# RWKV-style recurrence of a five-layer model: the second lane runs half an iteration behind the first

### What does this kernel compute?

```python
h = tok(x)                                   # table lookup, small MLP, layernorm
h = h + attn0(layernorm(h))                  # the recurrence (below): the change acts here
h = h + ffn0(layernorm(h))                   # 8 experts, top 2
h = h + attn1(layernorm(h))                  # windows of 64 tokens
h = h + ffn1(layernorm(h))                   # gates from a graph attention over 262,144 edges, 4 experts

# attn0, for each token, S a 64x64 state
def step(S, inp):
    r_t, dec_t, k_t, v_t, kk_t, a_t = inp
    b_t = kk_t * a_t
    sa = einsum('bvk,bk->bv', S, -kk_t)
    S = S * dec_t[:, None, :] + sa[:, :, None] * b_t[:, None, :] + v_t[:, :, None] * k_t[:, None, :]
    o_t = einsum('bvk,bk->bv', S, r_t)
    return (S, o_t)
# r, k, v, w, a, g: projections of x and its shifted copy, w, a, g through tanh / sigmoid and a second matrix
# o: group norm, + bonus, * g, @ W_o
# ffn1's gates
src, dst = edges + self loops; e = leaky_relu(a_src[src] + a_dst[dst])
alpha = softmax of e over the edges of one dst;  agg = segment_sum(h[src] * alpha, dst)
```

### What does the change do?

Each engine's body becomes a generator `lane(l,i,lo,hi,shift)`, which yields before every step the time at which the step stands in a table, and `together` always resumes the generator whose time is lowest. Lane 1 gets a shift of 46.0 in a period of 92.3. A loop body holds lane 0's iteration i, the second half of lane 1's iteration i-1 and the first half of lane 1's iteration i; half an iteration stands alone before the loop and half after it, in each run. The steps, their waits and their buffers are the same. A `burst` stands after a `yield`, so its sorting steps are issued when lane 0's generator is resumed for its next step; they are issued by lane 0 alone, as often as before.

```diff
+PE_AT=[8.2,12.7,15.7,17.4,20.7,21.7,23.4,33.3,36.4,37.9,39.7,41.9,43.8,45.7,47.6,49.5,51.4,52.9,54.4,56.3,57.9,59.2,61.0,63.3,65.6,67.4,68.5,69.0,69.6,70.8,71.9,72.6,73.8,74.9,75.6,76.8,79.5,88.0,90.3]
+ACT_AT=[8.8,13.1,15.4,16.3,17.9,19.2,19.9,20.6,21.2,21.8,23.9,26.0,26.6,27.2,33.9,36.8,38.1,46.3,50.2,53.3,56.9,58.4,59.6,61.7,67.8,68.9,71.1,74.1,77.2,79.2,81.1,82.8,83.2,88.4]
+DVE_AT=[0.5,16.9,18.3,19.8,20.7,21.2,21.8,22.5,26.4,27.2,27.9,28.5,29.2,29.8,30.5,31.2,31.8,40.4,42.7,44.3,45.3,46.0,48.1,51.9,54.8,64.0,66.3,69.9,72.9,75.9,77.6,78.7,79.6,83.3,84.0,84.7,85.3,86.0,86.7,90.8]
+PERIOD=92.3; LAG=46.0
+def halfway(at): return sum(t+LAG<PERIOD for t in at)
+def together(*lanes):
+    due=[[next(lane),k,lane] for k,lane in enumerate(lanes)]
+    while due:
+        first=min(due); first[0]=next(first[2],None)
+        if first[0] is None: due.remove(first)
...
-            def it(i):
+            def lane(l,i,lo=0,hi=len(PE_STEPS),shift=0.0):
+                at=[0]; B=L[l]
+                yield PE_AT[lo]+shift
                 def step(fn):
-                    for l in range(LANES):
-                        B=L[l]
-                        r=fn(l,B,lambda *n: wait(l,i,*n))
-                        r.then_inc(B.pe,1)
+                    k=at[0]; at[0]+=1
+                    if lo<=k<hi: fn(l,B,lambda *n: wait(l,i,*n)).then_inc(B.pe,1)
+                    return PE_AT[min(max(k+1,lo),len(PE_AT)-1)]+shift
...
-                step(xg)
+                yield step(xg)
...
-                with pe.Fori(i0,i1) as i:
-                    it(i)
+                together(lane(0,i0),lane(1,i0,0,HALF,LAG))
+                with pe.Fori(i0+1,i1) as i:
+                    together(lane(0,i),lane(1,i-1,HALF,len(PE_STEPS),LAG-PERIOD),lane(1,i,0,HALF,LAG))
+                together(lane(1,i1-1,HALF,len(PE_STEPS),LAG-PERIOD))
...
                 def burst(k):
-                    if i<ITA: steps_of(REC_AT[i][k])
+                    if i<ITA and l==0: steps_of(REC_AT[i][k])
...
-                step(oneh); burst(0)
-                step(lambda B,l:V.tensor_scalar(B.sg[:,:,:],B.sg[:,:,:],0.5,0.5,ALU.mult,ALU.add),"act:sgt")
+                yield step(oneh); burst(0)
+                yield step(lambda B,l:V.tensor_scalar(B.sg[:,:,:],B.sg[:,:,:],0.5,0.5,ALU.mult,ALU.add),"act:sgt")
```

More of the change, by code:

```diff
@@ L523, in proj @@
                     return r
-                step(proj)
+                yield step(proj)
                 def glin(l,B,w):
@@ L527, in glin @@
                     return r
-                step(glin)
+                yield step(glin)
                 def zz(l,B,w):
@@ L531, in zz @@
                     mm(B.ps[1][:,0:T],lora[:,0,:],B.th[:,:]); return mm(B.ps[1][:,T:2*T],lora[:,1,:],B.za[:,:])
-                step(zz)
+                yield step(zz)
                 def ss(l,B,w):
@@ L535, in ss @@
                     return mm(B.ps[2][:,0:T],onesblk[:,:],B.sq[:,:])
-                step(ss)
+                yield step(ss)
                 def vtok(l,B,w):
@@ L540, in vtok @@
                     return r
-                step(vtok)
+                yield step(vtok)
                 def gtk(l,B,w):
@@ L547, in gtk @@
                     return r
-                step(gtk)
+                yield step(gtk)
                 def each(o,a,b,l,B):
@@ L558, in BKt @@
                     return each(lambda c:B.ps[1][:,T+c*D:T+(c+1)*D],lambda c:B.K[:,c*D:(c+1)*D],lambda c:idh,l,B)
-                step(BKt)
+                yield step(BKt)
                 def At(l,B,w):
@@ L562, in At @@
                     return each(lambda c:B.ps[3][:,c*D:(c+1)*D],lambda c:B.AR[:,c,0,:],lambda c:idh,l,B)
-                step(At)
+                yield step(At)
                 def bon(l,B,w):
@@ L569, in bon @@
                     return r
-                step(bon)
+                yield step(bon)
                 def G1(l,B,w):
@@ L573, in G1 @@
                     return each(lambda c:B.ps[0][:,c*P:(c+1)*P],lambda c:B.B[:,c*D:(c+1)*D],lambda c:B.AR[:,c,:,:].rearrange("p a b -> p (a b)"),l,B)
-                step(G1)
+                yield step(G1)
                 def G2(l,B,w):
@@ L577, in G2 @@
                     return each(lambda c:B.ps[2][:,c*P:(c+1)*P],lambda c:B.K[:,c*D:(c+1)*D],lambda c:B.AR[:,c,:,:].rearrange("p a b -> p (a b)"),l,B)
-                step(G2)
+                yield step(G2)
                 def Lm(l,B,w):
@@ L581, in Lm @@
                     return each(lambda c:B.ps[1][:,c*D:(c+1)*D],lambda c:B.AR[:,c,0,:],lambda c:B.B[:,c*D:(c+1)*D],l,B)
-                step(Lm)
+                yield step(Lm)
                 def p2(l,B,w):
@@ L586, in p2 @@
                     return each(lambda c:B.ps[3][:,T+c*D:T+(c+1)*D],lambda c:B.lo[:,0,c,:],lambda c:B.g1[:,c,0,:],l,B)
-                step(p2)
+                yield step(p2)
                 def x2(l,B,w):
@@ L590, in x2 @@
                     return each(lambda c:B.ps[0][:,c*D:(c+1)*D],lambda c:B.pp[:,0,c,:],lambda c:B.dta[:,c,:],l,B)
-                step(x2)
+                yield step(x2)
                 def p4(l,B,w):
@@ L595, in p4 @@
                     return each(lambda c:B.ps[2][:,T+c*D:T+(c+1)*D],lambda c:B.pp[:,0,c,:],lambda c:B.pp[:,1,c,:],l,B)
-                step(p4)
+                yield step(p4)
                 def x4(l,B,w):
@@ L599, in x4 @@
                     return each(lambda c:B.ps[0][:,T+c*D:T+(c+1)*D],lambda c:B.p4[:,0,c,:],lambda c:B.dtb[:,c,:],l,B)
-                step(x4)
+                yield step(x4)
                 def p8(l,B,w):
@@ L603, in p8 @@
                     return each(lambda c:B.ps[1][:,c*D:(c+1)*D],lambda c:B.p4[:,1,c,:],lambda c:B.p4[:,0,c,:],l,B)
-                step(p8)
+                yield step(p8)
                 def x8(l,B,w):
@@ L607, in x8 @@
                     return each(lambda c:B.ps[1][:,T+c*D:T+(c+1)*D],lambda c:B.p8[:,c,:],lambda c:B.dta[:,c,:],l,B)
-                step(x8)
+                yield step(x8)
                 def EE(l,B,w):
@@ L619, in E2 @@
                     return each(lambda c:B.ps[0][:,T+c*D:T+(c+1)*D],lambda c:B.EE[:,0,c,:],lambda c:B.EE[:,1,c,:],l,B)
-                step(E2)
+                yield step(E2)
                 f2=lambda t: (lambda c: t[:,c,:,:].rearrange("p a b -> p (a b)"))
@@ L624, in Z0 @@
                     return each(lambda c:B.ps[2][:,c*P:(c+1)*P],lambda c:B.dtb[:,c,:],f2(B.YA),l,B)
-                step(Z0)
+                yield step(Z0)
                 def Z1(l,B,w):
@@ L628, in Z1 @@
                     return each(lambda c:B.ps[1][:,c*P:(c+1)*P],lambda c:B.E2[:,c,:],f2(B.Z0),l,B)
-                step(Z1)
+                yield step(Z1)
                 def Wf(l,B,w):
@@ L632, in Wf @@
                     return each(lambda c:B.ps[3][:,c*P:(c+1)*P],lambda c:B.EE[:,1,c,:],f2(B.Z1),l,B)
-                step(Wf)
+                yield step(Wf)
                 def W1T(l,B,w):
@@ L636, in W1T @@
                     return each(lambda c:B.ps[0][:,c*D:(c+1)*D],lambda c:B.Wy[:,c,1,:],lambda c:idh,l,B)
-                step(W1T)
+                yield step(W1T)
                 uu=lambda B,c: (B.Wy[:,0,0,:] if c==0 else B.U[:,c,:])
@@ L644, in U @@
                             return r
-                        step(U)
+                        yield step(U)
                     if c<3:
@@ L654, in Sp @@
                             return r
-                        step(Sp)
+                        yield step(Sp)
                     def Oc(l,B,w):
@@ L663, in Oc @@
                         return r
-                    step(Oc)
+                    yield step(Oc)
                 def h0(l,B,w):
@@ L669, in h0 @@
                     return r
-                step(h0)
+                yield step(h0)
                 def yT(l,B,w):
@@ L673, in yT @@
                     return each(lambda c:B.ps[2][:,T+c*D:T+(c+1)*D],lambda c:B.oc[:,c,:],lambda c:idh,l,B)
-                step(yT)
+                yield step(yT)
                 def wof(l,B,w):
@@ L847, in _, with lane @@
             for l in range(LANES): act.dma_start(L[l].tk[:,:],xr[l:l+1,:].broadcast_to((P,512))).then_inc(L[l].ld,16)
-            def it(i):
+            def lane(l,i,lo=0,hi=len(ACT_STEPS),shift=0.0):
+                at=[0]
+                yield ACT_AT[lo]+shift
                 def step(fn,*need):
-                    for l in range(LANES):
+                    k=at[0]; at[0]+=1
+                    if lo<=k<hi:
                         wait(l,i,*need)
                         fn(L[l]).then_inc(L[l].act,1)
-                for l in range(LANES):
+                    return ACT_AT[min(max(k+1,lo),len(ACT_AT)-1)]+shift
+                if lo==0:
@@ L860, in it @@
[L860 to L877, removed]
@@ L884, in it @@
[L884 to L889, removed]
+                yield step(lambda B:A.copy(B.x.rearrange("p h t -> p (h t)"),B.ps[0][:,:]),"pe:xg")
@@ new lines, in lane @@
+                yield step(lambda B:A.activation(B.th[:,:],B.ps[1][:,0:T],ACT.Tanh),"pe:proj")
```

(97 more changed lines are left out.)

38 lines of the change are left out of this document (7 added, 31 removed).

### Where does the old version spend its time?

The page is one execution under the profiler, slowest core; times in us unless marked ns, Lnnn a source line. Parts: engine busy times, 40 slices in busy tenths (PEclk is TensorE's granted clock), DMA queues, the critical chain, the costliest instruction groups (busy, mean ns, idle before and its releaser), DMA issues.

```text
span 5134.1 us, 73647 instructions
## 1 busy us (share of the span) xinstructions
PE 2645.9 (52%) x28112; PEld 1947.5 (38%) x29104; DVE 2403.9 (47%) x5226; ACT 1245.4 (24%) x2738; POOL 2766.8 (54%) x2870
## 2 busy tenths in 40 slices
PE   4666775574685677777587884022433424332000
PEld 3555664322564565665533763011222212221000
DVE  8866636678676323333446772023332432322344
ACT  2223223331443333333344442000110101100000
POOL 0000000000566377777777777777777777776773
PEclk8777887686897688888688995555555555555555
DMA  2032233372000651111162101022222212221113
GB/s 76 6 43 39 39 39 45 63 110 48 20 22 23 31 24 32 28 22 32 16 123 49 22 10 38 3 70 45 61 57 49 67 45 61 51 43 45 42 42 86
DMA packets 345120, 226.72 MB, mean 44 GB/s; under 512 B 214943, under 2 KB 302848, under 8 KB 342336
## 3 DMA queue, kind: packets, MB, share of 16 engines
q1 hardware_dynamic: 247472, 164.51, 16.2%
q0 software_dynamic: 92464, 49.28, 7.2%
q10 hardware_dynamic: 4896, 8.92, 0.7%
HBM read 136.08 MB, written 86.40 MB: 43 GB/s over the span
## 4 chain that ended last, share of the span: by engine, by line
POOL 30%; PE 27%; DVE 20%; issue 15%; DMA 4%; ACT 4%; SPq 0%; DVEq 0%; POOLq 0%; ACTq 0%
PE bank L495 26%; POOL arena L481 20%; POOL arena L491 5%; POOL edge_dst_terms L473 2%; POOL arena L451 2%; DVE arena L1072 2%; DVE arena L1071 2%; DMA arena<-sort_exchange 1%; DVE arena L1077 1%; DVE arena L1076 1%; DVE arena L1354 1%; DVE arena L1359 1%; DVE arena L1181 1%; DVE ln_stat L1183 1%; DVE ln_stat L1180 1%
## 5 line engine op out<-in xcount | busy, mean ns | idle before, releaser
L495 PE MATMUL bank<-arena 64*64 64x64 f32 (+11 forms) x25478 | 2340.1, 297 | 1625.9 <-ACT arena L972 1019.8
L495 PEld LDWEIGHTS bank<-arena 64*64 64x64 f32 (+5 forms) x25478 | 1574.3, 166 | 1752.7 <-ACT arena L972 1093.1
L481 POOL DMA_INDIRECT arena<-node_table,arena x1088 | 1030.1, 947 | 331.6 <-issue 331.6
L464 POOL DMA_INDIRECT arena<-node_table,arena x960 | 941.7, 981 | 292.6 <-issue 292.2
L451 POOL DMA_INDIRECT arena<-sorted_keys,key_block_idx x256 | 253.4, 990 | 519.2 <-DVE key_block_idx L1214 395.4
L444 POOL IOTA arena<- 128x1024 int32 x1 | 1.0, 990 | 872.0 <-DVE h_res L1159 872.0
L495 PE MATMUL bank<-ident,arena 128*128 128x128 f32 (+2 forms) x2048 | 293.8, 317 | 255.6 <-ACT arena L952 94.1
L495 PEld LDWEIGHTS bank<-ident,arena 128*128 128x128 f32 (+2 forms) x2048 | 263.3, 189 | 290.3 <-DVE arena L1360 104.8
L1414 DVE COPY arena<-arena 128x4 f32<-128x4 f32 x32 | 5.8, 182 | 643.4 <-DMA arena<-node_table,arena 642.9
L974 ACT ACTIVATE bank<-bank 128x512 f32<-128x512 f32 x32 | 18.6, 582 | 1187.2 <-DVE bank L1422 1187.2
L491 POOL DMA_INDIRECT arena<-sums_sorted,arena x256 | 261.7, 1022 | 79.1 <-issue 77.7
(11 more groups left out here) (384 smaller groups left out, 2871.9 us busy)
## 6 DMA issues: line engine op xcount, KB each, us to landing
arena<-expert_gates SPq DMA_DIRECT2D x64, 512.0 KB, 8.0
arena<-node_table,arena POOLq DMA_INDIRECT x2048, 2.4
sums_sorted<-arena SPq DMA_DIRECT2D x32, 768.0 KB, 3.3
expert_out<-arena SPq DMA_DIRECT2D x64, 256.0 KB, 2.5
arena<-expert_out SPq DMA_DIRECT2D x16, 1024.0 KB, 5.8
sort_exchange<-arena SPq DMA_DIRECT2D x14, 1024.0 KB, 3.9
early_rows<-arena POOLq DMA_DIRECT2D x15, 768.0 KB, 3.6
arena<-early_rows SPq DMA_DIRECT2D x15, 768.0 KB, 4.3
```

The lines of the kernel that those rows point to most:

```text
L464: G.indirect_dma_start(out=early_b[j%2][:,c,:],out_offset=None,in_=tbl, in_offset=bass.IndirectOffsetOnAxis(ap=gidx[:,j*CW+c:j*CW+c+1],axi ...
L481: G.indirect_dma_start(out=rch[:,j%NB,c,:],out_offset=None,in_=tbl, in_offset=bass.IndirectOffsetOnAxis(ap=gidx[:,CA+j*CW+c:CA+j*CW+c+1],a ...
L495: mm=lambda o,a,b,st=True,sp_=True: nc.tensor.matmul(o,a,b,start=st,stop=sp_,skip_group_check=True)
```

### What were the times without the change?

| | |
|---|---|
| median of 3 runs | 5142.88 us (5140.83 to 5151.86) |
| the profiled execution | 5135.82 us, its span 5134.1 us |
| TensorE busy | 2645.9 us (52%) |
| VectorE busy | 2403.9 us (47%) |
| ScalarE busy | 1245.4 us (24%) |
| GpSimd busy | 2766.8 us (54%) |
| chain that ended last, by engine | POOL 30%, PE 27%, DVE 20%, issue 15%, DMA 4%, ACT 4% |

### Faster or slower?

The edit cost 5.2% of the run time.

The kernel became slower: 5405.21 us (median of 9 runs, 5393.57 to 5418.54) against 5141.27 us (median of 10), a ratio of 1.0517 (95% interval 1.0500 to 1.0535). The profiled execution's span is 5399.6 us, against 5134.1.

The account below looks back on a forecast made before the run. The prediction took TensorE's idle at iteration ends and GpSimd's gapless work, moved only by run 0, as bounds: 80 + 25 = 105 us an iteration, run 0 882 against 843 us, so 5143 + 39 = 5182 us, range 5100 to 5255.

Parts of the forecast that it names:

- Run 1's iteration falls from 94 to 80 us, as each lane fills the other's idle TensorE time: Run 1: weaving the lanes fills part of TensorE's idle time, 80 us an iteration, between 72 busy and 94 before.
- Two thirds of 37 us of sorting is exposed, 25 us an iteration: Run 0, VectorE: bursts fall in lane 1's dense middle, exposing 25 of some 37 us of sorting an iteration.
- Run 0 takes 7.5 x 105 + 95 = 882 us: Run 0: iterations of 105 us plus lone halves at start and end, 882 us against 843 before, 39 more.
- The sort's term: Run 0's iteration: the exposed part of VectorE's sorting, put at 25 us.
- the base under it: Run 0's iteration: the 80 us estimated for a woven run 1 iteration, to which 25 us of sorting was added.
- Run 1 is not on the path that sets the end: GpSimd works without a gap to its last gathers, so whatever run 1 saves, GpSimd is no sooner free.
- The other half of the step: GpSimd's start: only a change of run 0 moves the end, one for one, here by 39 us.

### Why was the prediction wrong?

I forecast 5182 us, 39 more, in a range of 5100 to 5255; it was 5405. The direction was right, the size was not.

**The cause.** The two runs of the recurrence grew by 277 us together, run 0 by 203 and run 1 by 74, and the kernel by 264, as GpSimd had 9 us in hand (last step below). The main cause is the sort on VectorE in run 0: with the sort moved out of it, a woven run 0 took 815 us in place of 1046, so the sort costs 231 us there, where in step it costs about 94 (run 0's 843 against run 1's 749, an estimate from two runs): 137 us more. The in-step figure may be too low by up to 25 us, which would leave 112. Beside it:

- ScalarE's table loads, 8 of 1.28 us an iteration in place of 4. Taking all of them out shortened run 1 by 71.4 us woven and by 30.0 in step, run 0 by 48.1 and 3.2: 41 and 45 us more.
- The weave itself, without loads and without sort: run 1 took 751.7 us woven and 719.1 in step, 32.6 us more. Of these 14 lie in the seven iterations and 19 in the lone half iterations at the start and the end. Run 0's share was not measured by itself.

With 33 us for each run the three add up to 288 us, or 263 with the 112 for the sort, against 277.

**"Run 1's iteration falls from 94 to 80 us, as each lane fills the other's idle TensorE time": wrong, and the first cause of the miss.** It took 101.4 us, and in the middle of the run 102.4 against 92.1. The forecast needed 14 us less idle TensorE time in an iteration; it fell by 1.5 us, from 22.1 to 20.6. It was cut up instead: 135 us in 48 waits before, 126 us in 137 waits in a like stretch after. My reading is that in step a lane's steps hide the other's round trips to ScalarE and VectorE, while woven the engines work in order through a fixed mix of unrelated steps, and a ready step stands behind the other lane's unready one; in one place of run 1 a lane's Ln stood in ScalarE's order behind the other lane's copy, which waited 3.59 us for TensorE, and VectorE then idled for 6.89 us. How often that happens was not counted. What the forecast had put at nothing was the clock. The granted clock fell from 0.87 to 0.76, a mean of the 2.4 GHz and 1.2 GHz levels, and the same matmuls took 81.9 us an iteration in place of 70.1: more than the whole loss of 10.3 us. Without table loads weaving still cost 3.7 us an iteration (91.6 against 87.9), again in matmul time (76.1 against 70.7, at 0.83 against 0.87). With matmuls of zeros put into TensorE's waits the grant was 0.88 and the kernel's own matmuls took 80 us less over the kernel, but the added work ate the gain: run 1 took 852 us. What in the woven order lowers the clock was not shown. The many short waits are a likely part of it, but their number alone does not set it: over five iterations TensorE had 108 waits woven with the loads, at 0.76, and 112 without them, at 0.83. The Trainium skill (TensorE: Matmul & The Clock Gate, Part 1) says that the throttled clock is the default and activity releases it; the run with the filled waits agrees, its grant rose from 0.76 to 0.88.

**The table loads: missing from the sum.** Weaving cost run 1's iteration 10.3 us in the middle of the run with the loads and 3.7 without any, so 6.6 us go with them. They show as matmul time at the lower clock: taking the loads out gave back 5 us of TensorE's waiting an iteration both woven and in step, and in the woven order alone another 5.8 us of matmul time, at a grant of 0.83 in place of 0.76. The Trainium skill (ScalarE: Activation LUTs, "What ACT_TABLE_LOAD costs") gives 1283 ns for the load instruction, which the trace shows to the nanosecond, and (same page, "Table sets: the hidden batching unit") advises to batch calls by table set. The lanes in step did that without saying so: 4 loads an iteration served both. The change undid it.

**"Two thirds of 37 us of sorting is exposed, 25 us an iteration": about right.** Woven, run 0's iteration was 129.2 us with the sort and 100.4 without, 29 us. The mechanism was only partly the one that I named, the place of a burst just ahead of lane 0's next step: issuing bursts at once gave back 25 us of run 0. The rest, as I read it, is that VectorE has no long stretch left that neither lane needs. The VectorE timeline of the changed kernel in run 0 shows one such place (lines 1101 and 1102 are the sort's; fourteen more of them stand where the dots are):

```profile
241.00 0.42 DVE L1170 TENSOR_TENSOR arena<-bank,arena 128x256 f32<-128x256 f32 x1 [0.89 <-PE bank L509]
250.19 0.43 DVE L1146 TENSOR_SCALAR arena<-arena 128x512 f32<-128x512 f32 x1 [8.77 <-ACT arena L881]
250.53 0.69 DVE L1101 TENSOR_TENSOR arena<-arena 128x512 f32<-128x512 f32 x1
...
259.94 0.68 DVE L1102 TENSOR_TENSOR arena<-arena 128x512 f32<-128x512 f32 x1
260.65 0.69 DVE L1171 TENSOR_TENSOR arena<-bank,arena 128x512 f32<-128x512 f32 x1
```

VectorE idles 8.77 us for one lane's step, with the sort behind it in VectorE's order; then it sorts for 10.1 us, and both lanes' next steps stand behind the sort.

**"Run 0 takes 7.5 x 105 + 95 = 882 us": it took 1046.** The sort's term was 25 us an iteration and came to 29; the base under it was 80 and came to 100. The base is the term that was mis-sized most.

**"Run 1 is not on the path that sets the end": true for a gain, false for a loss.** I read GpSimd's unbroken work up to the last gathers as a shield. But its scatters for the second half of the tokens already need what comes after run 1, and before the change that was ready only 9 us before GpSimd came to it (the last term begun at 3157.7, the scatters that need it at 3167.0). With run 1 alone woven and run 0 in step, run 1 was 92 us longer than before, GpSimd waited 93 us in its scatters, and the kernel took 5210.1 us against 5141.5 (ratio 1.0143). In the full change, where run 0's delay holds GpSimd back as well, the wait is 74.5 us. That a gain in run 1 does not reach the end agrees with the kernel in step without table loads: its run 1 was 30 us shorter, its run 0 3 us, and it took 5132.6 us in one execution, 9 less. The other half of the step held: run 0's loss came through one for one, the early gathers starting 200.7 us later.

### What carries over to other kernels?

Two lanes in step already overlap: look at how many waits the idle time lies in before trying to fill it, and read the granted clock beside the idle time (0.87 to 0.76 here: 11.8 us more matmul time an iteration against 1.5 us of idle time won). A stagger on in-order engines costs what the pairing gave for nothing: a shared table load (4 more of 1.28 us here), a common idle stretch for background work (some 137 us here) and lone half iterations at the ends of each loop (19 us here). To compare the iterations of two schedules, take the first steps of one lane's iterations, from the middle of the loop: the distance over the whole run, divided by 7.5 and by 7, made two kernels look equal (90.0 and 90.1 us) that differ by 3.7 us an iteration. A busy path is no shield against a loss elsewhere: find what each of its parts needs and how long before it that is ready, also where the wait is zero.

### What did the runs show that I had not expected?

- An Ln followed by an Exp cost two loads in this program, one ahead of each (begun at 2263.13 and 2264.75 us in one iteration of the changed kernel). The Trainium skill (ScalarE: Activation LUTs, "Table sets: the hidden batching unit") gives one load for Ln then Exp from a set that holds both; the loads of this program were placed otherwise, and the measurement decides. The function after a load began 1.29 us after the load's start, so no further delay is seen behind it.
- The same woven run 1 took 823 us at a granted clock of 0.77 (over the run), and 841 and 840 us at 0.75 with run 0 left in step and with the sort moved out of run 0, where it began at another time. What makes the grant differ was not tried.
- A matmul of zeros in bfloat16, 128 by 128 columns, put into the waits had a mean of 233 ns, and 6 of them ahead of 19 of a lane's 39 steps raised the grant from 0.76 to 0.88 in run 1's last five iterations.
- Taking the table loads out moved the granted clock of the woven run 1 from 0.76 to 0.83, and that of the run in step not at all (0.87 both times).
